# Two convolution layers on 128x128 images: mixing per row frequency with phased weights, one group-statistics matmul, and reordered last steps, bands and first loads

### What is the reference?

```python
def _gn(v, G=32, eps=1e-5):
    ...
    m = jnp.mean(g, axis=(2, 3, 4), keepdims=True)
    s = jnp.var(g, axis=(2, 3, 4), keepdims=True)
    return ((g - m) / jnp.sqrt(s + eps)).reshape(v.shape)

def _L0_conv_ref(x, conv_w, conv_b, bias):
    TRUNC = 16
    w2d = jnp.broadcast_to(conv_w[..., None], conv_w.shape + (K,))     # K = 3
    conv_out = lax.conv_general_dilated(x, w2d, ..., padding=[(1, 1), (1, 1)])
    conv_out = conv_out + conv_b[None, :, None, None]
    x_fft = jnp.fft.fftn(x, axes=(2, 3))[..., :TRUNC, :TRUNC]
    k_fft = jnp.fft.fftn(w_pad, axes=(2, 3))[..., :TRUNC, :TRUNC]
    out_fft = jnp.einsum('bcxy,kcxy->bkxy', x_fft, k_fft)
    out = jnp.fft.ifftn(out_fft, s=(H, W), axes=(2, 3)).real
    return out + conv_out + bias

# layer 1: convolution by 10x10 tiles (8x8 kept), forward 2D transform of each tile,
# a product over channels for each frequency with (weight_re, weight_im), inverse transform
x = x + _L0_conv_ref(_gn(x), ...)
x = x + _L1_conv_ref(_gn(x), weight_re, weight_im)
```

### What does the change do?

- The mixing of layer 0 works per row frequency: eight matmuls with plus or minus the identity first put the real and imaginary parts together ("combine"), then each of 16 row frequencies has one matmul with weights that hold the three taps' phases, prepared once on GpSimd. The six tap matmuls go. The result leaves PSUM in four copies (two on VectorE, two on ScalarE) and is laid out anew by four DMAs of 128 short rows.
- Group mean and variance come from one matmul on spread-out statistics, and one aggregation of its result; the formula of the scale is shortened.
- In the convolution the next image's row transforms are one step earlier, the last step handles its two banks in turn, and the fill-in matmuls stand elsewhere; columns_dft writes up to four copies side by side (128 columns instead of 32), later ones overwriting the surplus.
- GpSimd's last band is split in two, and the waits of the bands are set one by one.
- At the start four row-pair chunks are loaded, then the last channel rows, then the other chunks, in an order of their own.

```diff
+        BANDS = [M_TILE + 1, 3 * M_TILE + 1, 5 * M_TILE + 1, 7 * M_TILE - 3, HALF]
+        BAND_AFTER = {1: 2, 3: 4, 4: 5}
         DVE_ROWS, ACT_ROWS = 3, 4
         TOP = DVE_ROWS + ACT_ROWS
         PADS = 31
+        BUSY, BEFORE_MEAN = 6, 3
         LAST = TRIPS - 1
-        MIXED_AFTER = [3, 6, 9, 12]
+        COMBINED_AFTER, MIXED_AFTER = 3, 9
+        Z_DMAS = 4
...
+        def mixed(cg):
+
+            src = wide[3][2 * TRUNC * cg:2 * TRUNC * cg + 2 * TRUNC, 0:4 * C]
+            return z_raw[:, cg:TRUNC:4, :], src.rearrange("p (f o) -> p f o", o=C)
+
+        def by_column_rank(eng, it, u):
+
+            eng.wait_ge(z_out, upto(it, u, 1, 1))
+            eng.wait_ge(z_out_act, upto(it, u, 1, 1))
+            row = 20 * W
+            for kg in range(Z_DMAS):
+                src = bass.AP(tensor=xp[:, :].tensor, offset=kg * row, ap=[[4 * row, 8], [C, TRUNC], [1, C]])
+                dst = bass.AP(tensor=xp[:, :].tensor, offset=12 * W + C * kg, ap=[[row, P], [1, C]])
+                eng.dma_start(dst, src).then_inc(z_done, 16)
...
+                if not first:
+                    by_column_rank(sp, it, u)
 
             halves(0, 0)
             rows_of_channels(0, 0, range(0, XH_BUFS))
-            row_pairs(0, 0, True)
+            row_pairs(0, 0, True, range(4))
             rows_of_channels(0, 0, range(XH_BUFS, XH_CHUNKS))
+            row_pairs(0, 0, True, range(4, GCHUNKS))
             sp.dma_start(wf[:, :, :], p_w).then_inc(weight_in, 16)
             sp.dma_start(q_in, q_w).then_inc(weight_in, 16)
...
-                pool.wait_ge(tb_ready, upto(it, u, TB_ALL, 2))
                 for b in range(1, len(BANDS)):
                     top, end = BANDS[b - 1], BANDS[b]
+                    if b in BAND_AFTER:
+                        pool.wait_ge(tb_ready, upto(it, u, TB_ALL, BAND_AFTER[b]))
...
+
+            pool.wait_ge(phase_in, 16 * 2)
+            w_of = [w[:, C * a:C * a + C].unsqueeze(1).to_broadcast([P, TRUNC, C]) for a in range(K0)]
+            at = [phase[:, a, :].unsqueeze(2).to_broadcast([P, TRUNC, C]) for a in range(K0)]
+            pool.tensor_tensor(wk[:, :, :], w_of[0], at[0], ALU.mult).then_inc(wk_step, 1)
+            for a in range(1, K0):
+                if a > 1:
+                    pool.wait_ge(wk_step, 2 * a - 1)
+                pool.tensor_tensor(wk_part, w_of[a], at[a], ALU.mult).then_inc(wk_step, 1)
+                pool.wait_ge(wk_step, 2 * a)
+                pool.tensor_tensor(wk[:, :, :], wk[:, :, :], wk_part, ALU.add).then_inc(wk_step, 1)
...
                 apart(dve)
-                dve.bn_aggr(sm[n][:, 0:2], st[:, :, :]).then_inc(stat_ready, 1)
+                link(dve.bn_aggr(triple[n][:, 1:3], st[:, :, :]))
+                dve.tensor_tensor(apiece[n][:, :, :], gmean[:, P:P + MEMBERS].unsqueeze(2).to_broadcast([P, MEMBERS, 3]),
+                                  triple[n][:, :].unsqueeze(1).to_broadcast([P, MEMBERS, 3]), ALU.mult).then_inc(stat_ready, 1)
 
             def spread(it, u, n):
 
                 m = sm[n]
-                dve.wait_ge(stat_mean, upto(it, u, 4, 2 * n + 1))
-                dve.tensor_copy(m[:, 9:10], ps[1][:, 0:1])
-                link(dve.tensor_tensor(m[:, 2:3], m[:, 0:1], ps[1][:, 0:1], ALU.subtract))
-                dve.scalar_tensor_tensor(m[:, 3:4], m[:, 2:3], m[:, 2:3], m[:, 1:2],
-                                         ALU.mult, ALU.add).then_inc(stat_ready, 1)
-
-            def variance(it, u, n):
-                dve.wait_ge(stat_mean, upto(it, u, 4, 2 * n + 2))
-                dve.tensor_scalar(sm[n][:, 4:5], ps[0][:, 0:1], EPS, None, ALU.add).then_inc(v_ready, 1)
+                dve.wait_ge(stat_mean, upto(it, u, 2, n + 1))
+                dve.bn_aggr(m[:, 9:11], ps[1][:, 0:3 * MEMBERS]).then_inc(v_ready, 1)
+                dve.wait_ge(v_ready, upto(it, u, 2, n + 1))
+                link(dve.tensor_scalar(m[:, 4:5], m[:, 10:11], EPS, None, ALU.add))
 
             def scale(it, u, n):
 
                 m = sm[n]
                 dve.wait_ge(sd_ready, upto(it, u, 2, n + 1))
-                link(dve.reciprocal(m[:, 6:7], m[:, 5:6]))
-
-                link(dve.tensor_scalar(m[:, 7:8], m[:, 6:7], m[:, 6:7], m[:, 4:5], ALU.mult, ALU.mult))
-                link(dve.tensor_scalar(m[:, 7:8], m[:, 7:8], -0.5, 1.5, ALU.mult, ALU.add))
-                link(dve.tensor_scalar(m[:, 6:7], m[:, 6:7], m[:, 7:8], None, ALU.mult))
+                link(dve.tensor_scalar(m[:, 7:8], m[:, 5:6], m[:, 5:6], m[:, 4:5], ALU.mult, ALU.add))
+                link(dve.reciprocal(m[:, 7:8], m[:, 7:8]))
+                link(dve.tensor_scalar(m[:, 6:7], m[:, 7:8], m[:, 5:6], 2.0, ALU.mult, ALU.mult))
                 return dve.tensor_scalar(m[:, 8:9], m[:, 9:10], m[:, 6:7], -1.0, ALU.mult, ALU.mult)
 
             def statistics(it, u):
...
                 dve.wait_ge(z_full, upto(it, u, 1, 1))
-                link(dve.tensor_copy(z_t, wide[3][:, 0:4 * C]))
-                dve.tensor_tensor(z_t[0:1, 0:C], z_t[0:1, 0:C], brow[:, :], ALU.add).then_inc(z_done, 1)
+                for cg in range(2):
+                    ins = dve.tensor_copy(*mixed(cg))
+                ins.then_inc(z_out, 1)
 
             def low_part(it, u, q):
                 dve.wait_ge(hi_done, upto(it, u, 4, q + 1))
...
                     j, par = n // 2, n % 2
                     dve.wait_ge(conv_full, upto(it, u, CONV_FILLS, n + 1))
-                    dst = xr[u][:, 8 * j + par:8 * j + 8:2, :]
-                    dve.tensor_tensor(dst, ps[2 * (j % 2) + par][:, :].rearrange("p (r w) -> p r w", w=W), dst,
+                    rows_at = [xr[u][:, 8 * j + odd:8 * j + 8:2, :] for odd in range(2)]
+                    dve.tensor_tensor(rows_at[par], ps[2 * (j % 2) + par][:, :].rearrange("p (r w) -> p r w", w=W), rows_at[par],
                                       ALU.add).then_inc(conv_done, 1)
-                    if par:
+                    for odd in ((par,) if j == CONV_STEPS - 1 else (0, 1) if par else ()):
 
                         dve.wait_ge(conv_done, upto(it, u, CONV_FILLS, n + 1))
-                        rowstats(xr[u], 2 * j)
-                        last = rowstats(xr[u], 2 * j + 1)
+                        last = dve.bn_stats(st[:, 2 * j + odd, :], rows_at[odd])
                 average(1, last)
 
...
 
             def spectrum_normalised(it, u):
 
                 act.wait_ge(norm_ready, upto(it, u, 2, 1))
-                act.wait_ge(uu_out, upto(it, u, 1, 1))
-                act.activation(u_t, u_t, ACT.Copy, scale=sm[0][:, 6:7]).then_inc(uu_done, 1)
+                act.wait_ge(x_full, upto(it, u, 1, 1))
+                act.activation(x_t, wide[0].rearrange("p (k m) -> p k m", m=2 * TRUNC), ACT.Copy,
+                               scale=sm[0][:, 6:7]).then_inc(uu_done, 1)
                 act.wait_ge(uu_done, upto(it, u, 2, 1))
-                act.activation(u_t[:, 0, 0, 0:1], u_t[:, 0, 0, 0:1], ACT.Identity, bias=dcs[:, :]).then_inc(uu_done, 1)
-
-            def mixed(it, u, q):
-                act.wait_ge(y_full, upto(it, u, 4, q + 1))
-                act.copy(y_t[:, q, :], wide[q][:, 0:2 * K0 * C]).then_inc(y_done, 1)
+                act.activation(x_t[:, 0, 0:1], x_t[:, 0, 0:1], ACT.Identity, bias=dcs[:, :]).then_inc(uu_done, 1)
+
+            def summed(it, u):
+
+                act.wait_ge(z_full, upto(it, u, 1, 1))
+                for cg in range(2, 4):
+                    ins = act.copy(*mixed(cg))
+                ins.then_inc(z_out_act, 1)
...
         def _(pe):
-            def mean(it, u, n, j):
-
-                pe.wait_ge(stat_ready, upto(it, u, 4, 2 * n + j + 1))
-                pe.matmul(ps[1 - j][:, 0:1], gmean[:, :], sm[n][:, 0:1] if j == 0 else sm[n][:, 3:4],
+            def mean(it, u, n):
+
+                pe.wait_ge(stat_ready, upto(it, u, 2, n + 1))
...
                     pe.wait_ge(b_done, upto(it, u, 4, 4))
                 for kx in part:
-                    ins = pe.matmul(wide[0][:, 32 * kx:32 * kx + 32], b_t[:, 2 * kx:2 * kx + 2, :].rearrange("p k c -> p (k c)"),
-                                    dft[:, :], start=True, stop=True)
+                    times = min(4, TRUNC - kx)
+                    ins = pe.matmul(wide[0][:, 32 * kx:32 * kx + 32 * times].rearrange("p (t n) -> p t n", n=2 * TRUNC),
+                                    b_t[:, 2 * kx:2 * kx + 2, :].rearrange("p k c -> p (k c)"),
+                                    dft[:, :].unsqueeze(1).to_broadcast([P, times, 2 * TRUNC]), start=True, stop=True)
...
-
-                for q in groups:
-                    if q == 0:
-                        pe.wait_ge(uu_done, upto(it, u, 2, 2))
-                    pe.matmul(wide[q][:, 0:2 * K0 * C], u_t[:, q, :, :].rearrange("p kx n -> p (kx n)"), wm[:, :],
-                              start=True, stop=True).then_inc(y_full, 1)
-
-            def sum_taps(it, u):
-                pe.wait_ge(y_done, upto(it, u, 4, 4))
-                for n in range(2 * K0):
```

(194 more changed lines are left out.)

87 lines of the change are left out of this document (47 added, 40 removed).

### What did one profiled run look like?

One profiled execution on the slowest core, in us unless ns is written; L12 is line 12 of the kernel. 1 busy time (PEld: TensorE's weight loads), 2 busy tenths in 40 slices (PEclk: granted clock), 3 DMA queues, 4 the chain that ended last, 5 costly groups with the idle time before them and its releaser, 6 DMA issues.

```text
span 2537.9 us, 65670 instructions
## 1 busy us (share of the span) xinstructions
PE 2391.3 (94%) x27748; PEld 1939.8 (76%) x27748; DVE 1808.9 (71%) x3219; ACT 1261.7 (50%) x2194; POOL 718.3 (28%) x984
## 2 busy tenths in 40 slices
PE   1799999999999999999999999999999999999987
PEld 1488695977869698695977869688695977869686
DVE  3377686877768678686877768677686777768755
ACT  1246354554636446364554636456354554636444
POOL 3615123151320415123151330415113151330410
PEclk8799999999999999999999999999999999999989
DMA  9514518054360724518054270624518054360402
GB/s 259 179 24 125 143 46 221 11 162 97 89 179 14 211 44 120 148 46 220 15 162 95 86 182 14 197 58 118 150 44 215 14 163 101 88 180 14 121 1 68
DMA packets 237063, 280.80 MB, mean 111 GB/s; under 512 B 18660, under 2 KB 215780, under 8 KB 232420
## 3 DMA queue, kind: packets, MB, share of 16 engines
q1 hardware_dynamic: 235040, 275.06, 40.2%
q10 hardware_dynamic: 1732, 1.54, 0.2%
HBM read 209.42 MB, written 67.11 MB: 109 GB/s over the span
## 4 chain that ended last, share of the span: by engine, by line
PE 76%; DVE 16%; issue 3%; ACT 2%; SPq 2%; POOL 0%; DVEq 0%; DMA 0%; POOLq 0%; ACTq 0%
PE pw L1083 15%; PE pw L1062 13%; PE ps L985 9%; PE ps L1135 7%; DVE u L650 7%; PE ps L1041 6%; DVE s_x L636 6%; PE ps L991 5%; PE ps L1108 4%; PE ps L1001 3%; PE pw L904 3%; PE pw L969 2%; PE pw L925 2%; PE pw L941 2%; PE pw L935 1%
## 5 line engine op out<-in xcount | busy, mean ns | idle before, releaser
L435 POOL TENSOR_TENSOR pairs<-s_x 128x504 f32<-128x504 f32 (+1 forms) x272 | 278.2, 1023 | 1026.7 <-DMA s_x<-in_x_dram 814.3
L1062 PE MATMUL pw<-fwd,xp 100*128 100x100 f32 x4096 | 547.4, 279 | 12.9 <-issue 7.0
L636 DVE COPY s_x<-pw 64x400 f32<-64x400 f32 x768 | 440.0, 573 | 132.2 <-PE pw L1062 122.8
L1062 PEld LDWEIGHTS pw<-fwd,xp 100*128 100x128 f32 x4096 | 513.1, 197 | 21.9 <-DVE s_x L636 9.5
L785 ACT COPY xp<-ps 100x512 f32<-100x512 f32 x512 | 297.6, 585 | 291.9 <-PE ps L1041 290.5
L1083 PE MATMUL pw<-wf,s_x 128*128 128x128 f32 x3200 | 394.9, 279 | 1.6
L1083 PEld LDWEIGHTS pw<-wf,s_x 128*128 128x128 f32 x3200 | 371.1, 192 | 4.9 <-issue 4.1
L820 ACT COPY u<-pw 128x512 f32<-128x512 f32 (+1 forms) x416 | 235.2, 569 | 256.0 <-PE pw L1083 256.0
L650 DVE TENSOR_TENSOR u<-ps,u 100x512 f16<-100x512 f32 x512 | 313.3, 683 | 47.3 <-ACT u L831 44.5
L1041 PE MATMUL ps<-ident,s_x 128*100 128x128 f32 x2048 | 322.2, 285 | 15.3 <-DVE s_x L617 15.1
L516 DVE BATCH_NORM_STATS2 st<-xr 128x6 f32<-128x512 f32 x512 | 318.2, 682 | 22.2 <-DMA xr<-in_x_dram 17.8
(11 more groups left out here) (83 smaller groups left out, 2342.9 us busy)
## 6 DMA issues: line engine op xcount, KB each, us to landing
xr<-in_x_dram SPq DMA_DIRECT2D x64, 1024.0 KB, 15.7
out_dram<-xr SPq DMA_DIRECT2D x256, 256.0 KB, 3.4
s_x<-in_x_dram SPq DMA_DIRECT2D x496, 128.0 KB, 3.0
xp<-in_x_dram SPq DMA_DIRECT2D x128, 256.0 KB, 3.7
u<-in_x_dram SPq DMA_DIRECT2D x128, 256.0 KB, 3.5
wf<-in_p_w_dram SPq DMA_DIRECT2D x1, 3200.0 KB, 12.6
xr<-in_q_w_dram SPq DMA_DIRECT2D x1, 3200.0 KB, 19.7
s_x<-in_x_dram SPq DMA_DIRECT2D x16, 96.0 KB, 2.4
```

Of the source, the lines that this page charges most:

```text
L435: pool.tensor_tensor(two[:, :, 1:W - 1], dst[:, :, 0:W - 2], dst[:, :, 2:W], ALU.add).then_inc(pool_step, 1)
L636: ins = dve.tensor_copy(dst, src[:, v])
L1062: ins = pe.matmul(pw[(m // 2) % 2][:, m % 2, PX * j:PX * j + PX], px[m % 2][0:PX, P * j:P * j + P], fwd[0:PX, :], start=True, stop=True)
```

### What were the times without the change?

| | before |
|---|---|
| time, median of 3 runs | 2529.73 us (2526.83 to 2538.34) |
| the profiled execution: its own time, its span | 2539.78 us, 2537.9 us |
| mean granted TensorE clock | 0.969 |
| TensorE matmul busy | 2391.3 us (94%), 27748 instructions |
| VectorE, ScalarE, GpSimd busy | 1808.9 us (71%), 1261.7 us (50%), 718.3 us (28%) |
| DMA, mean | 111 GB/s |

### What did the forecast say?

TensorE, busy 94% of the span, was taken to bound the kernel. Mixing -38, start -15, bands 0, boundary 0 and clock -25 us summed to -78 us: about 2450 us, range 2400 to 2495.

### What happened to the run time?

Faster: a run takes 3.5% less time than it did.

| | before | after |
|---|---|---|
| time, median | 2533.11 us (2526.83 to 2538.34) | 2444.29 us (2442.21 to 2446.52) |
| ratio after / before | | 0.9651, 95% interval 0.9623 to 0.9678 |
| span of the profiled execution | 2537.9 us | 2440.4 us |
| mean granted TensorE clock | 0.969 | 0.993 |
| TensorE matmul busy | 2391.3 us (94%) | 2303.1 us (94%) |

What follows compares the result with a forecast made beforehand.

Steps and rivals of the forecast that it cites:

- TensorE bounds the kernel: Whole kernel: TensorE is busy for 94% of the span, so only its work, its waits and its clock count.
- The mixing: Mixing matmuls: new work of 3.3 us replaces 6.2 us an image; 2.5 us counted over 15 images: -38 us.
- The clock: Behind the convolutions: low clock loses 3.5 us an image; the 128-column transform regains half: -25 us.
- The rival: Narrow-transform follow-up: new order and single statistics matmul keep clock at 1.00, time within 5 us of 2444; chance unstated.
- The boundary: Around the statistics: one round trip (about 1 us) goes, but the row transform moves ahead and filler stays: 0.
- The start: First loads: earlier channel rows cut TensorE's 20.1 us wait, GpSimd work gives part back: -15 us.
- The bands: Third gather still waits for GpSimd's second band, most of 15.1 us; only later bands are regrouped: 0.
- The other side: Mixed values' four DMAs land 5 us late, clock drop deepens 2 us: 15 images, about 2555 us; slower 0.06.

### Why was the prediction right on the whole, and where its steps missed?

The kernel takes 2444.3 us where 2533.1 us were measured before, a ratio of 0.9651 (0.9623 to 0.9678). The prediction said 2450 us, in a range of 2400 to 2495 us. The main causes are two: TensorE's clock no longer falls behind the convolutions, because the column transform there streams 128 columns instead of 32 (29.0 us when only this is changed in the kernel before), and the back transpose with the mixing takes 2.16 us less in each image (34.6 us when only the mixing is changed). A third, smaller one is the last convolution step, which handles its two banks in turn (9.9 us).

**TensorE bounds the kernel.** Right. It is busy for 94% of the span before and after, and its busy time fell by 88.2 us (2391.3 to 2303.1 us) of the 97.5 us by which the two profiled spans differ.

**The mixing, said to be worth 2.5 us an image, 38 us.** Right in mechanism, about a sixth too large. The prediction put the new matmuls at 3.3 us. The timeline of the kernel after shows both parts between the transposes:

```profile
775.78 0.43 PE L994 MATMUL pw<-xp,ident 128*64 128x256 f32 x1
...
777.66 1.95 PE L1191 MATMUL ps<-ident,u 128*100 128x128 f32 x16
...
780.11 1.24 PE L1191 MATMUL ps<-ident,u 128*100 128x128 f32 x8 [0.49 <-DVE u L695]
781.28 0.30 PE L1005 MATMUL pw<-wk,xp 128*32 128x64 f32 x2
...
782.31 3.29 PE L1191 MATMUL ps<-ident,u 128*100 128x128 f32 x24
```

The combining takes 777.66 - 775.78 = 1.88 us and the mixing 782.31 - 781.28 = 1.03 us, 2.9 us together, where the old matmuls cost 6.2 us. The difference is 3.3 us, but the stage went from 13.65 to only 11.49 us: now VectorE's subtractions at 0.6 to 0.7 us each set part of the pace (the wait of 0.49 us for L695). With outputs on 64 rows of PSUM, 16 records that stream 256 columns took 1.88 us (0.12 us each), half of the 0.23 us each that the old tap matmuls took with outputs on 128 (44.2 us for 192 records). This agrees with what the Trainium skill, in "TensorE: Matmul & The Clock Gate", section "Part 3: Packing small matmuls — row/col tiling", says: small matmuls that use different parts of the array run at the same time. With the new mixing put into the kernel before by itself, the kernel took 2498.4 us, 34.6 us less, and the stage took the same 11.49 us.

**The clock, of which half the loss was counted back, 25 us.** The mechanism named was right; both of its sizes missed, and their product came near by luck. The prediction took 3.5 us an image for the loss, from a stretch of some 9 us at 0.50 (the 1.2 GHz level). That was one of the two longest stretches: behind 14 of the 15 convolutions that have a successor the clock was at 0.50 for 3 to 10 us, behind one not at all, 5.2 us in the mean. In the kernel after it stayed at 1.00 behind every one. With only the width added, an image took 1.9 us less (23.93 instead of 25.56 us from first tile to first product, 41.99 instead of 42.22 us ahead of it). And all of it came back, not half: 15 x 1.9 = 28 us, where 25 us were counted. (With 7.4 us at the start of the kernel this makes up the 35.5 us between the profiled spans of that kernel and of before; the medians differ by 29.0 us.) Behind the last convolution, which has no transform to widen, other fill stands now, and its first tiles take 23.1 instead of 27.2 us. With only the width taken back to 32 columns, the kernel after took 2498.0 us, 53.7 us more, and its windows show 0.50 again. With only the width added, the kernel before took 2504.1 us, 29.0 us less, and its windows show 1.00. So the width is the cause, both ways. The rival, that the new order with less idle time kept the clock up, fell: the narrow and the wide kernel have the same order, the same idle time before the tiles (0.50 and 0.51 us) and the same pace in the column transform (3.07 us for 26 records each), and only the narrow one falls to 0.50. The wide columns cost nothing: 26 records take 3.07 us at either width, in which the loading of the weights is busy for 2.98 us. The Trainium skill, "TensorE: Matmul & The Clock Gate", section "What's actually happening", says that a monitor of the engine's recent activity gates its clock. The runs agree in that the work ahead of the drop decides, but with one warning for the reader: the engine's busy share in the profile did not tell the drop. In the 3 us that hold the transform TensorE was busy for 2.99 us in the narrow and for 3.00 us in the wide kernel, and the wide one kept 1.00 through a window with 2.32 of 3 us.

**Why the two do not add up.** Mixing alone gave 34.6 us, and everything except the width gave 35.0 us (2498.0 us): without the width, the shorter boundary, the start and the bands were worth nothing on top. The stretch from convolution to first tile took 41.18 us, 1.6 us less than with the mixing alone (42.75 us), and the one from first tile to first product 26.51 us, 1.5 us more (25.00 us). The clock was low for 8.7 us an image there, for 6.1 us with the mixing alone and for 5.2 us before. The width is worth 29.0 us by itself and 53.7 us in the presence of the rest. Why the low stretch is longer was not isolated.

**The boundary, counted as 0.** Wrong, it gave 1.06 us an image, 17.5 us in all. The prediction saw one statistics round trip go but held that the filler would keep its place and cover the gain. It overlooked the last step: with the two banks in turn, VectorE's addition and statistics of the first bank run while TensorE still works on the second. With that step alone put back, convolution to first tile took 41.91 instead of 41.16 us and the kernel 2454.2 us, 9.9 us more. The width gives another 0.23 us of the 1.06 us (41.99 instead of 42.22 us with only the width added), as some of the low stretches of before began up to 3.6 us ahead of the first tile. This leaves 0.1 us an image for the single statistics matmul and the moved fill together, so that what the prediction did say of them, nothing on balance, came close.

**The start, said to give 15 us through the earlier channel rows.** The size was near (11.4 us), the reason was wrong. TensorE's last row transform did start 14 us earlier (45.7 instead of 59.5 us), but the new mixing lays its result out by four DMAs, and in the first image these were issued behind the loads of row pairs and weights, when the DMA engines moved 360 GB/s: TensorE waited 19.6 us for them, 16.5 us of it in flight, instead of 20.1 us for the rows. With the first loads back in the old order the DMAs took 1.87 us, the first convolution matmul came at 88.7 instead of 88.3 us, and the kernel took 2446.9 us. Most of the gain came with the new mixing, which by itself moved the first convolution from 99.7 to 92.7 us. The old one ended in an addition of 64 values on VectorE that took 6.53 us in the first image and 0.21 us in each other one. It ended 0.1 us behind a GpSimd instruction that had started before it; in the kernel before with the wide transform it took 3.73 us and again ended 0.1 us behind such an instruction. TensorE waited 7.2 us for it; the new mixing adds these values by matmuls and waits 4.9 us for its DMAs. The rest is shorter matmul work: the mixing went from 8.9 to 6.7 us, and the column transform from 7.0 to 5.4 us, with the granted clock at 0.67 instead of 0.50 from 60 to 70 us. The wide transform alone moved the start to 92.3 us, yet taking only the width out of the kernel after left it at 88.7 us, as TensorE waits for the DMAs there at either width (15.9 and 19.6 us).

**The bands, counted as 0, as the third gather would still wait for GpSimd.** Not tested by themselves. In the kernel before this wait came in 7 images, 1.2 to 1.8 us each, 10.3 of the 15.1 us of waits for gathers. With only the width added it was gone, so that it needed no new bands. From first tile to first product the kernel after takes 23.11 us, the kernel before with the clock held up 23.93 us; the 0.8 us an image between them belong to the other parts of the change together, which part was not isolated, and the prediction had none of it.

**The other side, that the four DMAs land 5 us late in each image.** It did not come. TensorE waited for them once, in the first image (19.6 us, 1 time), and in none of the others.

**Not foreseen: 6.3 us given back** in the products and the second transpose (0.22 + 0.09 + 0.11 us an image). With the mixing alone the first products kept their time (33.05 us) and the second ones took the same 18.13 us as after, so the 0.09 us are the mixing's and the 0.22 us are not. Why the first products take longer was not isolated.

### What carries over to other kernels?

Look at the granted clock by windows of a few microseconds and not by its mean: 0.969 hid stretches at half clock behind nearly every convolution, worth 29 us alone and 54 us together with other gains. Where matmuls are paced by their weight loads, more columns can be free, and here up to 96 surplus columns a matmul kept the clock up; test such a step by itself, since the busy share does not show it. A gain on the critical path can be lost in the clock behind it, and a load moved ahead is worth nothing if the next thing that the path waits for is another transfer behind the same traffic. When a small instruction takes thirty times as long in one image as in the others, look at what the other engines run beside it. And read the length of a low stretch in many images: the one read here was twice the mean.

### What did the runs show of the hardware that was not expected?

- The same order of work, with 32 or up to 128 columns in 16 matmuls, at the same pace (26 records in 3.07 us), leaves the granted clock at 0.50 or at 1.00 in the windows behind it; the kernel takes 2498.0 or 2444.3 us.
- The clock stayed at 1.00 across windows in which TensorE was busy for 2.32 of 3 us (kernel after) and 2.62 and 2.76 of 3 us (kernel before with wide columns).
- Four on-chip DMAs of 32 KB took 1.87 us to land, from the last issue on, when the DMA engines moved little else (33 GB/s) and 16.5 us behind the first loads (360 GB/s).
- A VectorE addition of 1x64 values took 6.53 us in one kernel and 3.73 us in another, each time up to 0.1 us behind the end of a GpSimd instruction of 6.9 us that had started before it; elsewhere it took 0.21 us.
